# Loading three chunks of W2 earlier in a one-core graph-attention and expert-FFN kernel, with VectorE's splits placed anew around LayerNorm 2

**Profiler page.** One profiled execution on the slowest core, in us unless ns is written; L12 is line 12 of the kernel. 1 busy time (PEld: TensorE's weight loads), 2 busy tenths in 40 slices (PEclk: granted clock), 3 DMA queues, 4 the chain that ended last, 5 costly groups with the idle time before them and its releaser, 6 DMA issues.

```text
span 134.2 us, 4262 instructions
## 1 busy us (share of the span) xinstructions
PE 123.7 (92%) x1920; PEld 105.2 (78%) x1920; DVE 73.5 (55%) x156; ACT 48.3 (36%) x87; POOL 17.0 (13%) x46
## 2 busy tenths in 40 slices
PE   6999989999999999999999999994199989999992
PEld 2499966997898599789967768994198979877881
DVE  0645949966037823448789970400903949767031
ACT  3040055060733023049992845105600704492000
POOL 7206089940000000000000000000000010000000
PEclk9999999999999999999999999999757999999999
DMA  4999999999999999999999999999500000000012
GB/s 151 398 420 414 422 422 418 418 381 396 413 423 415 422 418 427 420 420 415 418 413 427 420 324 358 420 418 418 237 27 0 0 5 5 0 0 5 0 32 85
DMA packets 6421, 39.00 MB, mean 291 GB/s; under 512 B 1210, under 2 KB 1674, under 8 KB 1796
## 3 DMA queue, kind: packets, MB, share of 16 engines
q1 hardware_dynamic: 6100, 38.49, 70.8%
q10 hardware_dynamic: 304, 0.25, 0.6%
HBM read 38.34 MB, written 0.39 MB: 289 GB/s over the span
## 4 chain that ended last, share of the span: by engine, by line
PE 46%; DMA 36%; DVE 10%; ACT 3%; issue 2%; SPq 0%; DVEq 0%
DMA ring<-weights 36%; PE acc L779 24%; DVE w_lo L602 7%; ACT w_hi L398 3%; PE stat L779 2%; PE aux L840 2%; PE aux L842 2%; PE aux L841 2%; PE aux L779 2%; PE stat L840 2%; PE stat L842 1%; PE stat L841 1%; PE aux L1022 1%; DVE part L701 1%; PE aux L1009 1%
## 5 line engine op out<-in xcount | busy, mean ns | idle before, releaser
L779 PE MATMUL acc<-k,ring 128*64 128x96 f32 x704 | 30.8, 247 | 0.0
L779 PEld LDWEIGHTS acc<-k,ring 128*64 128x64 f32 x704 | 29.5, 137 | 1.2 <-issue 0.7
L602 DVE TENSOR_TENSOR w_lo<-ring,w_hi 128x2048 fp32r<-128x2048 f32 x10 | 22.8, 2285 | 7.6 <-ACT w_hi L398 7.6
L398 ACT CAST w_hi<-ring 128x2048 fp32r<-128x2048 f32 x10 | 18.8, 1898 | 18.4 <-DMA ring<-weights 18.4
L779 PE MATMUL acc<-q,ring 128*64 128x96 f32 x512 | 22.4, 247 | 0.0
L779 PEld LDWEIGHTS acc<-q,ring 128*64 128x64 f32 x512 | 21.3, 137 | 1.0 <-issue 0.8
L779 PEld LDWEIGHTS acc<-xc,ring 128*64 128x64 f32 x256 | 10.7, 137 | 1.6 <-DMA ring<-weights 1.6
L779 PE MATMUL acc<-xc,ring 128*64 128x96 f32 x256 | 11.4, 247 | 0.5 <-DMA ring<-weights 0.3
L378 POOL TENSOR_SCALAR hot<-scratch,ecol_f,code 128x96 bf16<-128x96 f32 x12 | 11.1, 942 | 3.8 <-DVE code L546 3.8
L383 POOL TENSOR_TENSOR rstd_n<-rscr_n,mhalf 96x1 f32<-96x1 f32 x1 | 0.6, 570 | 80.3 <-DVE rscr_n L704 80.3
L403 ACT CAST w_hi<-ring 128x512 fp32r<-128x512 f32 x8 | 4.4, 616 | 16.0 <-DMA ring<-weights 16.0
(11 more groups left out here) (177 smaller groups left out, 173.5 us busy)
## 6 DMA issues: line engine op xcount, KB each, us to landing
ring<-weights SPq DMA_DIRECT2D x36, 1024.0 KB, 18.9
x_sb<-xT SPq DMA_DIRECT2D x1, 240.0 KB, 2.9
out<-v2n_all SPq DMA_DIRECT2D x1, 192.0 KB, 2.1
out<-v2n_all SPq DMA_DIRECT2D x2, 96.0 KB, 1.7
x_sb<-xT ACTq DMA_DIRECT2D x1, 144.0 KB, 3.1
b_all<-b ACTq DMA_DIRECT2D x3, 32.0 KB
cols_sb<-cols SPq DMA_DIRECT2D x1, 56.0 KB, 7.4
ecol<-edge_cols SPq DMA_DIRECT2D x1, 18.0 KB, 8.6
```

What stands on the lines that cost most here:

```text
L398: act.copy(w_hi[:, parts_of(c)], ring[:, c % RING]).then_inc(hi_done, 1)
L602: dve.tensor_tensor(w_lo[:, parts_of(c)], ring[:, c % RING], w_hi[:, parts_of(c)].bitcast(F32), ALU.subtract).then_inc(lo_done, 1)
L779: last = nc.tensor.matmul(to[j:j + STRIP, first:first + N], w[:, j:j + STRIP], rhs, start=start, stop=stop)
```

**Old kernel.**

| | before |
|---|---|
| time, median of 3 runs | 134.71 us (134.41 to 136.02) |
| profiled execution, own time | 135.94 us |
| its span | 134.2 us |
| granted TensorE clock, mean | 0.975 |
| busy: PE / PEld / DVE / ACT / POOL | 123.7 / 105.2 / 73.5 / 48.3 / 17.0 us |
| chain that ended last: PE / DMA / DVE / ACT | 46% / 36% / 10% / 3% of the span |

**Task.**

```python
xn = layernorm(x)
q, k, v = xn @ wq.T + bq, xn @ wk.T + bk, xn @ wv.T + bv
q2, k2, v2 = heads(q @ wiq.T + biq), heads(k @ wik.T + bik), heads(v @ wiv.T + biv)
attn = softmax(q2 @ k2.T / sqrt(64) + mask)
x1 = x + merge(attn @ v2) @ wo.T + bo
xf = layernorm(x1)
logits = xf @ Wr + br                       # 8 experts
weights = softmax(where(logits >= second_largest(logits), logits, -inf))
h = gelu(einsum('td,edh->eth', xf, W1) + b1)
out = x1 + einsum('etd,te->td', einsum('eth,ehd->etd', h, W2) + b2, weights)
```

**Modification.** W2's first three chunks move forward in the load queue: chunks 0 and 1 of W2 are loaded as chunks 28 and 29, ahead of W1, and its chunk 2 between W1's second and third chunks. TensorE's order of multiplication stays as it was; `MULTIPLIED` and `done_count` keep the counts on `chunk_done` right now that the two orders differ. On VectorE, the low parts of W2's chunks 0 and 1 (now 28 and 29) stand ahead of the residuals, nothing stands between the centering and LayerNorm 2's sum, the split of b2 moves behind the first half of the hidden layer, and the splits of W2's chunks 2 and 3 follow later. On ScalarE the casts of W2's first three chunks all stand ahead of the square.

```diff
-ORDER += [(m, i) for m in (WIV, WO, W1, W2) for i in range(CPM)]
+ORDER += [(m, i) for m in (WIV, WO) for i in range(CPM)]
+ORDER += [(W2, 0), (W2, 1), (W1, 0), (W1, 1), (W2, 2), (W1, 2), (W1, 3), (W2, 3)]
+
+MULTIPLIED = [c for c in range(CHUNKS) if ORDER[c][0] != W2] + [c for c in range(CHUNKS) if ORDER[c][0] == W2]
...
+        def done_count(m, h):
+
+            return MULTIPLIED.index(last_chunk_of(m, h)) + 1
...
             act.copy(b2_stack, b2_sb).then_inc(b2_hi, 1)
+            split_hi(28)
+            split_hi(29)
             split_hi(32)
-            split_hi(33)
             act.wait_ge(x1_centered, 4)
             act.activation(x1_sq[:, :, :], x1c[:, :, :], ACT.Square).then_inc(x1_squared, 1)
-            split_hi(34)
...
             attention_sum(0)
             attention_sum(1)
-            dve.wait_ge(low_rows_ready, 1)
-            dve.wait_ge(b2_hi, 1)
-            dve.scalar_tensor_tensor(b2_stack, b2_stack.bitcast(F32), low_rows[STACK_ROWS, :], b2_sb,
-                                     ALU.mult, ALU.add).then_inc(b2_split, 1)
-            split_lo(32)
+            split_lo(28)
+            split_lo(29)
...
             for i in range(4):
                 dve.tensor_tensor(pair_of(x1c, i), pair_of(x1, i), of_token(stat[:, 0:N], PER), ALU.subtract)\
                     .then_inc(x1_centered, 1)
-            split_lo(33)
             dve.wait_ge(x1_squared, 1)
...
             hidden(0)
-            split_lo(34)
+            dve.wait_ge(low_rows_ready, 1)
+            dve.wait_ge(b2_hi, 1)
+            dve.scalar_tensor_tensor(b2_stack, b2_stack.bitcast(F32), low_rows[STACK_ROWS, :], b2_sb,
+                                     ALU.mult, ALU.add).then_inc(b2_split, 1)
             weigh(0)
             hidden_lo(0)
             hidden(1)
-            split_lo(35)
+            split_lo(32)
             weigh(1)
             hidden_lo(1)
+            split_lo(35)
...
-            quad_chunk(28, quad_places(w1_bank[0]), x1c, ready_x1)
+            quad_chunk(30, quad_places(w1_bank[0]), x1c, ready_x1)
...
-            quad_chunk(29, quad_places(w1_bank[0]), x1c, ready_x1)
+            quad_chunk(31, quad_places(w1_bank[0]), x1c, ready_x1)
...
-            quad_chunk(30, quad_places(w1_bank[1]), x1c)
+            quad_chunk(33, quad_places(w1_bank[1]), x1c)
...
-            quad_chunk(31, quad_places(w1_bank[1]), x1c)
+            quad_chunk(34, quad_places(w1_bank[1]), x1c)
...
-                split_chunk(32 + 2 * half, h_hi, h_lo, w2_bank)
+                split_chunk((28, 32)[half], h_hi, h_lo, w2_bank)
                 for quarter in W2_QUARTERS:
-                    split_chunk(33 + 2 * half, h_hi, h_lo, *quarter)
+                    split_chunk((29, 35)[half], h_hi, h_lo, *quarter)
```

More of the change, by code:

```diff
@@ L406, in value_rows @@
             def value_rows(h):
-                act.wait_ge(chunk_done, last_chunk_of(WV, h) + 1)
+                act.wait_ge(chunk_done, done_count(WV, h))
                 act.activation(cut(nat, h), stat[0:N, :], ACT.Copy, scale=rstd_n[:, 0:1]).then_inc(v_nat, 1)
@@ L425, in v2n_copy @@
             def v2n_copy(h):
-                act.wait_ge(chunk_done, last_chunk_of(WIV, h) + 1)
+                act.wait_ge(chunk_done, done_count(WIV, h))
                 act.copy(v2n[:, 8 * h:8 * h + 8], iv_bank[h][0:N, :].rearrange("p (h d) -> p h d", h=8))\
@@ L528, in evacuate @@
                 else:
-                    dve.wait_ge(chunk_done, last_chunk_of(m, i) + 1)
+                    dve.wait_ge(chunk_done, done_count(m, i))
                     to, count = quad(k, i), KG
@@ L689, in _ @@
             dve.wait_ge(xb_ready, 1)
-            residual(chunk_done, last_chunk_of(WO, 0) + 1, 0, 4, tiles(acc[0], 4))
+            residual(chunk_done, done_count(WO, 0), 0, 4, tiles(acc[0], 4))
             residual(tile_done, 1, 4, 6, tiles(acc[1], 2))
             residual(tile_done, 2, 6, 7, tiles(aux[0], 1))
-            residual(chunk_done, last_chunk_of(WO, 1) + 1, 7, 8, tiles(aux[2], 1))
+            residual(chunk_done, done_count(WO, 1), 7, 8, tiles(aux[2], 1))
             dve.wait_ge(x1_ready, 4)
@@ L738, in hidden @@
             def hidden(h):
-                dve.wait_ge(chunk_done, last_chunk_of(W1, h) + 1)
+                dve.wait_ge(chunk_done, done_count(W1, h))
                 dve.tensor_tensor(quad(hid, h), tiles(w1_bank[h], KG), of_token(rstd[:, 1], KG), ALU.mult)\
```

**Outcome.** Change in run time: -5.8%.

The changed kernel took 127.53 us (median of four runs, 127.46 to 127.75); the kernel before took 135.37 us (134.41 to 136.33) in the same comparison. The ratio is 0.9424, with a 95% interval of 0.9342 to 0.9506. The kernel before scatters by 1.9 us and the changed one by 0.3 us. A ratio leaves out executions over 1.5% slower than the fastest of the same kernel, a median counts all.

What follows compares the result with a forecast made beforehand. The prediction took the kernel to be bound by VectorE where the change acts; the wait, half clock and sums gave 7.8 us, short waits returning a little, so 134.71 less about 7.7 gave 127.0 us, range 125.9 to 129.0.

Steps and rivals of the forecast that it cites:

- The wait of 4.70 us would go: TensorE's idle time before the first residual, behind the split of W2's late first chunk on VectorE: all 4.70 us go.
- The 5.0 us at half clock would shrink to 2.5 us: TensorE over 97 to 102 us, granted clock 0.50: without the wait, the 5.00 us shrink to about 2.5 us.
- The 0.64 us that TensorE waited for the sums would go: VectorE's split between the centering and the reduction moves behind, freeing the 0.64 us that TensorE waited.
- The displaced splits would fall where TensorE has other work: VectorE's splits moved to later places: they fall where TensorE has other work; no size given.
- Short waits on the residuals would return a little: Short waits on the residuals, hidden by the half clock, may return a little, against the 7.8 us gained.
- The role of the load order: Load queue: chunks loaded four slots earlier, W2's first two landing near 82 and 85 us, their splits fitting VectorE's idle time.
- The way to slower: Second early chunk lands as late as 97 us, holding the residuals until 101.2 us: 139.6 us; chance of slower 0.01.

**Why the prediction was right on the cause, and where it was off.**

The main cause is that LayerNorm 2's residuals no longer stand behind the split of a late chunk on VectorE. In the kernel before, VectorE came to that split first, and only then to the residuals; TensorE waited 4.70 us for the first residual, and then ran at half clock (0.50 from 97 to 102 us). With that one wait put back into the changed kernel, by moving a single split of a chunk whose cast starts at 92.50 us ahead of the residuals, the kernel took 134.53 us instead of 127.53, with a wait of 4.75 us and a granted clock of 0.50 after it.

- **The wait of 4.70 us would go.** It did: LayerNorm 2's mean began 4.87 us sooner on TensorE (5.24 us, less 0.37 us by which this execution was ahead already). The casts of W2's first two chunks were expected to end near 86.2 and 88.1 us and the second split near 90.8 us; the second cast ended at 87.65 us and the second split at 90.37 us, and the first residual then waited 0.29 us for TensorE.
- **The 5.0 us at half clock would shrink to 2.5 us.** They did: between the mean and W1's first chunk the kernel gained another 2.51 us, and the clock shows 1.0 from 97 to 102 us where it showed 0.50. That the wait was the cause is shown by a run: with the kernel before left as it was, but matmuls without use put into TensorE's wait, that stretch ran at full clock and W1's first chunk began 2.58 us sooner, while the residuals came as late as ever. With the split ahead of the sums moved away as well, the granted clock was 1.0 in each of four executions, and from the first residual to W1's first chunk it took 2.57 us less than in the kernel before. The Trainium skill, in "TensorE: Matmul & The Clock Gate", section "What's actually happening", says that the throttled state is the default and that activity releases it. The trace agrees: the clock fell within the 4.70 us of idleness (0.85 over 92.2 to 97 us), was 0.50 after it, and stayed at 1.00 where the idleness was filled.
- **The 0.64 us that TensorE waited for the sums would go.** They did: the kernel gained 0.71 us between W1's first chunk and the variance. With the load order changed but the split left between the centering and the sum, the wait was 0.65 us and the time 128.04 us.
- **The displaced splits would fall where TensorE has other work.** They did: from the variance to the end of the span, the two kernels differ by 0.04 us.
- **Short waits on the residuals would return a little.** They didn't: from 92.2 to 97 us TensorE was busy for all of the 4.80 us. This is the step that missed. Together with the two terms that came out larger by 0.07 and 0.17 us it makes 8.1 us in the traces, against the 7.7 us of the forecast. The measured medians differ by 7.84 us (135.37 to 127.53). The forecast was 127.0 us, 0.5 us too low, as it started from a median before of 134.71 us, and that of the comparison was 135.37 us. That it came so near is in part luck: the terms were read from an execution of 135.94 us and taken off a median of 134.71 us; taken off the time of the execution that they were read from, they give 128.2 us, 0.7 us too high.
- **The role of the load order.** The prediction's argument went by way of the earlier landing of W2's chunks. That landing does remove the wait, but it isn't needed: with the load order of before, and VectorE's residuals and sums simply put ahead of the splits, the kernel took 127.63 us, no different from the whole change. With the load order alone it took 128.04 us. Each half removes the large wait by itself, so the effects of the halves don't add up.
- **The way to slower**, a second early chunk landing as late as 97 us, didn't occur: the load queue ran as before (the chunk in its 33rd place was cast from 91.95 us, against 92.19 us), and both early chunks were there when ScalarE was free for them, from 83.95 us on.

**What to carry to other kernels.**

On an engine that takes its instructions in order, look for preparation of later data (a cast, a split) that waits for a load and stands ahead of work on which the busiest engine waits; either give it data that has landed by then, or put it behind that work if it has slack. Price such a wait as its length plus what the clock loses after it: here 4.7 us of waiting cost about 7.2 us in the traces (4.70 us and 2.51 us). When a change has two halves that remove the same wait, run each alone before crediting either.

**What the runs showed of the hardware that was not expected.**

Whether a short wait can cost the clock as well stays open. With the long wait filled, two of four executions lost part of the clock (mean 0.987; 135.09 and 135.24 us, against 132.74 and 133.78 us at 1.0), and the profiled one shows where: a chunk of W1 took 4.51 us instead of 2.86 us, right after a wait of 0.64 us and 1.50 us of the router's matmuls, which are 8 columns wide. With the load order alone, which has such a wait of 0.65 us and no long one, one of four executions took 129.9 us at 0.987, the others 127.89 to 128.04 us at 1.0. The three kernels with neither a split ahead of the sums nor the long idle stretch (the changed one, VectorE's order alone, and the filled wait with the split moved) kept 1.0 in all twelve executions. But the kernel before, in its profiled execution, had the same wait and the same router matmuls and showed full clock afterwards:

```profile
108.00:120.00 12.00, 11.96 (x225) 10.70 (x226) 7.74 (x22) 5.54 (x11) 0.57 (x1) 1.00 0.01 1
```

So the loss doesn't follow each time, it was traced in one execution only, and what decides it is not shown.

The long wait costs steadiness as well as time, and not the same in each execution. With it put back into the changed kernel, where no split stands ahead of the sums, six executions with a mean clock of 0.987 took 133.82 to 134.75 us and four with 0.972 to 0.974 took 134.76 to 135.42 us. The kernel before shows the same two levels: the five executions at 0.987 have a median of 134.47 us, the fourteen at 0.974 or 0.975 a median of 135.7 us. Only executions of the lower level were traced, so what sets the level is not shown. The changed kernel and VectorE's order alone, with neither wait, scattered by 0.3 and 0.2 us at 1.0.
